# Projection units and two heads of the context product get a PSUM bank of their own in an eight-core attention and channel-mix kernel

## The edit

Bank 4 becomes a bank for units and "bursts". A unit is now single: it fills bank 4, ScalarE drains it if it is a key or query unit, VectorE if it is a value unit, and then it also adds the bias, which was a matmul with a row of ones before. Units are issued behind the iteration's second score half and ahead of its second context half (in segments' first and last iterations behind both), one per iteration in the first 64 and two in every four later. Score halves have banks 0 and 1, and 2 and 3, for themselves. The contexts of heads 0 to 5 collect in banks 5 to 7; those of heads 6 and 7 are made in a burst of 8 matmuls every fourth iteration in bank 4, drained by ScalarE into one of two small buffers, and GpSimd adds the two bursts of a segment; they are stored, or added to memory, by a DMA of their own. The usual form of the attention and the channel mix behind it now stand in the first branch. A few preparations of the start are reordered. SBUF is laid out anew to hold the bias as f32.

```diff
@@ unit_plan
-    early = [("V", c, p) for c in (0, 1) for p in range(4)]
-    early += [("Q", c, p) for c in (2, 3) for p in range(4)]
-    early += [("K", c, p) for c in (2, 3) for p in range(4)]
-    early += [("V", c, p) for c in (2, 3) for p in range(4)]
+    early = [("V", 0, i) for i in range(8)] + [("V", 1, i) for i in (1, 0, 3, 2, 5, 7, 4, 6)]
+    early += [("Q", c, i) for c in (2, 3) for i in range(8)]
+    early += [("K", c, i) for c in (2, 3) for i in range(8)]
+    early += [("V", c, i) for c in (2, 3) for i in range(8)]
     for n, u in enumerate(early):
-        after[2 * n + 1] = u
+        after[n] = u
     for blk in (1, 2):
         c0 = 2 * blk + 2
-        late = [(kind, c, p) for kind in "KV" for c in (c0, c0 + 1) for p in range(4)]
+        late = [(kind, c, i) for kind in "KV" for c in (c0, c0 + 1) for i in range(8)]
         for n, u in enumerate(late):
-            after[72 * blk + 4 * n + 1] = u
+            after[72 * blk + 4 * (n // 2) + 1 + n % 2] = u
...
+    burst_at = {4 * b + 11: b for b in range(NB)}
+    ustream = []
+    for n in range(NIT + LAG):
+        if n in burst_at:
+            ustream.append(("B", burst_at[n]))
+        if n in after:
+            ustream.append(after[n])
...
+    def bank4_free(e, key):
+        u = uidx[key]
+        if u:
+            last = ustream[u - 1]
+            if last[0] == "V":
+                e.wait_ge(s_uv, by_dve[last] + 1)
+            else:
+                e.wait_ge(s_ua, by_act[last] + 1)
@@ TensorE
-                e.matmul(bank(b), oneb[:], bvz[:, dh * 512:dh * 512 + 512], start=True, stop=False)
...
         def scores(n, hf):
-            b = begin(("S", n, hf))
+            b = 2 * hf
+            if n:
+                e.wait_ge(s_ex, 2 * n - 1 + hf)
...
+        def unit_now(kind, c, i):
+            bank4_free(e, (kind, c, i))
+            inputs_ready(c)
+            unit(kind, c, i, 4).then_inc(s_uf, 1)
+
+        def burst(b):
+            e.wait_ge(s_pr, 2 * b + 2)
...
+            bank4_free(e, ("B", b))
+            for g in (6, 7):
+                for m in range(4 * b, 4 * b + 4):
...
+                    r = e.matmul(ps[:, o:o + W], vN[half][:, kk * D + g * 128:kk * D + g * 128 + 128],
...
+            r.then_inc(s_uf, 1)
...
-            for g in range(hf * 4, hf * 4 + 4):
-                o = 2048 + (g // 2) * 512 + (g % 2) * W
+            for g in (range(4), range(4, 6))[hf]:
+                o = 2560 + (g // 2) * 512 + (g % 2) * W
...
                 scores(n, 0)
                 if m >= 0:
                     ctx(m, 0)
+                if n in burst_at:
+                    burst(burst_at[n])
                 scores(n, 1)
+                if n in after:
+                    unit_now(*after[n])
                 if m >= 0:
                     ctx(m, 1)
-            if n in after:
-                pair(*after[n])
+            if n in after and m >= 0 and m % KPB in (0, KPB - 1):
+                unit_now(*after[n])
@@ ScalarE
                 if n >= 2 * RING:
                     e.wait_ge(s_cx, 2 * (n - 2 * RING) + 2)
+                    e.wait_ge(s_uf, uidx["B", n // 4 - 3] + 1)
...
+            def bank4(key):
+                e.wait_ge(s_uf, uidx[key] + 1)
+                if key[0] != "B":
+                    unit_evict(*key, 4).then_inc(s_ua, 1)
+                    return
...
+                e.activation(c67[(s + second) % 2][:], bank(4, 2 * W), AF.Copy).then_inc(s_ua, 1)
...
                 exps(n, 0)
-                if j == 2 and b >= 1 and n - 1 not in after:
+                if j == 2 and b >= 1:
                     recip(b - 1)
+                if n in burst_at:
+                    bank4(("B", burst_at[n]))
                 exps(n, 1)
                 if j == 1 and b >= 1:
                     log_den(b - 1)
-                    if n in after:
-                        recip(b - 1)
-                if n in after:
-                    pair_evict(*after[n])
+                if n in after and after[n][0] != "V":
+                    bank4(after[n])
...
-        with e.If_ne(over, 0):
-            attention(True)
-        with e.Else():
-            attention(False)
...
+        with e.If_eq(over, 0):
+            attention(False)
+            channel_mix()
+        with e.Else():
+            attention(True)
+            channel_mix()
@@ VectorE
+            def values(n):
+                if n in after and after[n][0] == "V":
...
+                    e.tensor_tensor(vN[h][:, o:o + 512], bank(4), bvb[:, dh * 512:dh * 512 + 512],
+                                    op=OP.add).then_inc(s_uv, 1)
...
-                e.tensor_copy(cxo[:, 4 * W:8 * W], psap(3072, [[512, 2], [1, 2 * W]])).then_inc(s_ed, 1)
+                e.tensor_copy(cxo[:, 4 * W:6 * W], bank(7, 2 * W)).then_inc(s_ed, 1)
...
                 if j == 0 and 1 <= b <= NB:
                     sum1(b - 1, 1)
-                    sum23(b - 1)
+                    values(n - 1)
+                    sum2(b - 1)
+                    sum3(b - 1)
...
+                if j == 1:
+                    values(n - 1)
                 if j == 0 and b >= 2 and b - 2 < NB:
                     scale(b - 2, 1)
...
                 if j == 2 and b < NB:
                     sum1(b, 0)
+                    values(n - 1)
+                if j == 3:
+                    values(n - 1)
                 if j == 2 and 1 <= b <= NB:
                     scale(b - 1, 0)
@@ GpSimd
+        def add_67(s):
+            e.wait_ge(s_ua, by_act["B", 2 * s + 1] + 1)
+            e.tensor_tensor(c67[s % 2][:], c67[s % 2][:], c67[1 - s % 2][:], op=OP.add).then_inc(s_67, 1)
```

More of the change, by code:

```diff
@@ L32 @@
 BASE = 16512
-CONST_BYTES = 4096
+CONST_BYTES = 2368
 KV0 = BASE + CONST_BYTES
@@ L39 @@
 XT0 = XN0 + 4096
-QST0 = XT0 + 8192
-BVZ0 = QST0 + 2048
-A0 = BVZ0 + 2048
+BVB0 = XT0 + 8192
+A0 = BVB0 + 4096
 QSL0 = A0
@@ L47 @@
 CXO0 = D10 + 7296
-EG0 = CXO0 + 7296
+C670 = CXO0 + 5472
+EG0 = C670 + 3648
 MT0 = EG0 + 43776
@@ L133, in build_nc @@
     xt = [at("xt%d" % i, D, F32, XT0 + 4096 * i) for i in range(2)]
-    qst = [at("qst%d" % i, 512, BF16, QST0 + 1024 * i) for i in range(2)]
-    bvz = at("bvz", D, BF16, BVZ0)
+    qst = [at("qst%d" % i, 512, BF16, KV0 + 32768 + 14336 + 1024 * i) for i in range(2)]
+    bvb = at("bvb", D, F32, BVB0)
     qsl = at("qsl", 2 * GW, BF16, QSL0)
@@ L139, in build_nc @@
     d1 = at("d1", 16 * W, BF16, D10)
-    cxo = at("cxo", GW, F32, CXO0)
+    cxo = at("cxo", 6 * W, F32, CXO0)
+    c67 = [at("c67_%d" % i, 2 * W, F32, C670 + 1824 * i) for i in range(2)]
     eg = [at("eg%d" % i, 2 * GW, BF16, EG0 + 7296 * i) for i in range(RING)]
@@ L208, in build_nc @@
     s_lv, s_ra = sem("lnvar"), sem("rstda")
-    s_bz, s_fr, s_pw, s_flag = sem("bvz"), sem("fr"), sem("pow"), sem("flag")
+    s_fr, s_pw, s_flag = sem("fr"), sem("pow"), sem("flag")
+    s_sf, s_ex, s_uf, s_ua, s_uv = (sem("scores"), sem("exps"), sem("unitfilled"), sem("unitact"), sem("unitdve"))
+    s_67 = sem("sum67")
     s_fill, s_dr, s_half = sem("filled"), sem("drained"), sem("halffilled")
@@ L219, in build_nc @@
     s_rl, s_sq, s_sg, s_ml, s_fin = sem("relu"), sem("square"), sem("sigm"), sem("mul"), sem("fin")
[L223 to L224 removed]
+    start = [("T", t) for t in range(4)] + [("K", 0, 0), ("K", 0, 1)] + [("T", t) for t in range(4, 8)]
+    start += [("K", 1, 0), ("K", 1, 1), ("K", 0, 2), ("T", 8), ("K", 0, 3), ("K", 1, 2), ("K", 1, 3), ("G", 0)]
     start += [("Q", 0, p) for p in range(4)] + [("G", 1), ("QM",), ("Q", 1, 0), ("GG", 0), ("GG", 1)]
@@ L227, in build_nc @@
     after = unit_plan()
[L228 to L236, removed]
+    use = {key: u for u, key in enumerate(start)}
+    pair_no = {key: k for k, key in enumerate(key for key in start if key[0] in "KQ" and len(key) == 3)}
+    burst_at = {4 * b + 11: b for b in range(NB)}
[5 more added lines that the diff above has]
+            ustream.append(after[n])
+    uidx = {key: u for u, key in enumerate(ustream)}
+    by_act = {key: k for k, key in enumerate(key for key in ustream if key[0] != "V")}
+    by_dve = {key: k for k, key in enumerate(key for key in ustream if key[0] == "V")}
+    def bank4_free(e, key):
[6 more added lines that the diff above has]
+                e.wait_ge(s_ua, by_act[last] + 1)
     norm_at, stats_at, root_at = {}, {}, {}
@@ L266, in fbank_free @@
         elif n == 0:
-            e.wait_ge(s_dr, len(stream))
-        elif n <= 2:
+            e.wait_ge(s_ex, 2 * NIT)
+        elif n == 1:
+            e.wait_ge(s_ua, len(by_act))
+        elif n <= 3:
             e.wait_ge(s_ea, SEGS)
@@ L314, in unit @@
                                  wv[:, cj * D + dh * 512:cj * D + dh * 512 + 512],
-                                 start=False, stop=(cj == 7))
+                                 start=(cj == 0), stop=(cj == 7))
             else:
@@ L391, in scores @@
                 if s % NSL == 0:
-                    e.wait_ge(s_dr, use["K", 2 * blk + 1, 3] + 1)
+                    if blk == 0:
```

(141 more changed lines are left out.)

72 lines of the change are left out of this document (37 added, 35 removed).

## The computation

```
x: (4, 4096, 1024) f32, 8 heads of 128
h = layernorm(x)
q, k, v = h @ Wq + bq, h @ Wk + bk, h @ Wv + bv            # (b, n, 8, 128)
scores = einsum('bngh,bmgh->bnmg', q, k) / sqrt(1024)
probs  = softmax(scores, axis=-1)                          # over the 8 heads g, not over the keys
x = x + einsum('bnmg,bmgh->bngh', probs, v)
h = layernorm(x); hp = h shifted by one row
xr, xk = mu_r * h + (1 - mu_r) * hp, mu_k * h + (1 - mu_k) * hp
x = x + sigmoid(xr @ W_r.T) * (square(relu(xk @ W_k.T)) @ W_v.T)
```

## The kernel as it stood

| | before |
|---|---|
| median of 3 runs | 1272.03 us (1271.89 to 1275.28) |
| the profiled execution: its own time, its span | 1272.34 us, 1270.8 us (core 4, the slowest) |
| the eight cores' spans, granted clock | 1256.0 to 1270.8 us, 0.958 to 0.965 |
| busy: TensorE, VectorE, ScalarE, GpSimd | 1034.7, 870.5, 902.5, 59.5 us |
| 240 to 330 us (units every second iteration): TensorE, ScalarE busy | 80.7, 68.2 of 90 us |
| 420 to 560 us (units every fourth iteration) | 123.5, 123.7 of 140 us |
| chain that ended last | PE 45%, ACT 17%, DVE 14%, issue 12% |

### Its profile

How to read it: one execution, slowest core, us unless ns; L and a number is a source line. 1 busy time by engine, 2 the same in 40 slices (tenths; PEclk the granted TensorE clock), 3 DMA queues, 4 the chain that set the end, 5 groups by cost and what they waited for, 6 DMA issues and landing times.

```text
span 1270.8 us, 23163 instructions; the slowest of 8 cores (1256.0 to 1270.8 us)
## 1 busy us (share of the span) xinstructions
PE 1034.7 (81%) x7446; PEld 701.7 (55%) x7530; DVE 870.5 (68%) x917; ACT 902.5 (71%) x1190; POOL 59.5 (5%) x97
## 2 busy tenths in 40 slices
PE   4884787889987888888788898876788737999998
PEld 2452355555555665666565665665566535555554
DVE  5312466555579878788978777799798956665763
ACT  3553567777778898888889888998899834455542
POOL 2001000000000000000000000000000010000000
PEclk9897999999999999999999999999899968999999
DMA  9846056411136346548876623459465360344401
GB/s 284 268 38 64 6 123 131 102 54 50 43 97 155 84 102 83 102 86 143 137 107 71 113 48 67 65 80 256 66 149 105 68 155 1 100 131 130 138 35 67
DMA packets 110982, 130.39 MB, mean 103 GB/s; under 512 B 80304, under 2 KB 93760, under 8 KB 109904
## 3 DMA queue, kind: packets, MB, share of 16 engines
q1 hardware_dynamic: 106560, 97.36, 34.6%
q0 software_dynamic: 4304, 31.52, 13.5%
HBM read 82.64 MB, written 52.50 MB: 106 GB/s over the span
## 4 chain that ended last, share of the span: by engine, by line
PE 45%; ACT 17%; DVE 14%; issue 12%; DMA 6%; SPq 3%; POOL 1%; ACTq 1%; another core or an unknown queue 0%; DVEq 0%; POOLq 0%
PE ps L320 11%; ACT eg L609 10%; PE ps L313 9%; PE ps L395 7%; PE ps L413 7%; PE ps L490 4%; DMA qsl<-qd 3%; DVE eg L884 3%; PE ps L479 2%; PE ps L468 2%; DVE xr L979 2%; DVE xk L972 2%; DVE d L867 2%; SPq L1142 2%; DVE d L872 2%
## 5 line engine op out<-in xcount | busy, mean ns | idle before, releaser
L609 ACT ACTIVATE eg<-ps 128x912 bf16<-128x912 f32 x576 | 514.8, 932 | 25.8 <-PE ps L395 19.3
L395 PE MATMUL ps<-qsl,kT 128*128 128x228 bf16 x2304 | 321.4, 264 | 105.3 <-ACT eg L609 74.5
L395 PEld LDWEIGHTS ps<-qsl,kT 128*128 128x128 bf16 x2304 | 200.7, 98 | 200.4 <-issue 167.9
L413 PE MATMUL ps<-eg,vN 128*128 128x228 bf16 x2304 | 308.7, 265 | 2.7 <-DVE cxo L893 2.7
L884 DVE TENSOR_TENSOR eg<-eg,rr 128x3648 bf16<-128x3648 bf16 x144 | 295.1, 2050 | 7.2 <-ACT rr L620 7.2
L867 DVE TENSOR_TENSOR d<-eg 128x1824 bf16<-128x1824 bf16 x144 | 159.0, 1104 | 144.5 <-ACT eg L609 144.4
L413 PEld LDWEIGHTS ps<-eg,vN 128*128 128x128 bf16 x2304 | 227.5, 99 | 10.2 <-issue 3.1
L313 PE MATMUL ps<-wv,xnT 128*128 128x512 bf16 x502 | 122.8, 385 | 19.5 <-ACT eg L609 13.7
L320 PE MATMUL ps<-xnT,wk 128*128 128x512 bf16 x486 | 114.1, 388 | 24.6 <-ACT eg L609 15.1
L320 PEld LDWEIGHTS ps<-xnT,wk 128*128 128x128 bf16 x512 | 49.1, 99 | 83.3 <-issue 31.3
L877 DVE TENSOR_TENSOR den<-d 128x912 f32<-128x912 bf16 x72 | 79.8, 1108 | 12.3 <-DVE d L872 12.1
(11 more groups left out here) (100 smaller groups left out, 832.3 us busy)
## 6 DMA issues: line engine op xcount, KB each, us to landing
ctxd<-cxo POOLq DMA_DIRECT2D x27, 912.0 KB, 8.0
qsl<-qd SPq DMA_DIRECT2D x34, 456.0 KB, 6.9
xt<-x SPq DMA_DIRECT2D x24, 512.0 KB, 5.1
x<-x SPq DMA_DIRECT2D x17, 512.0 KB, 6.6
ctxd<-cxo SPq DMA_DIRECT2D x9, 912.0 KB, 5.0
out<-x SPq DMA_DIRECT2D x16, 512.0 KB, 2.7
cxi<-ctxd SPq DMA_DIRECT2D x9, 512.0 KB
xs<-x SPq DMA_DIRECT2D x8, 512.0 KB, 12.5
```

Of the source, the lines that this page charges most:

```text
L395: r = e.matmul(ps[:, o:o + W], kT[blk % 2][:, g * 1024 + kk * 128:g * 1024 + kk * 128 + 128], qsl[:, (s % 2) * GW + g * W:(s % 2) * GW + ( ...
L413: r = e.matmul(ps[:, o:o + W], vN[blk % 2][:, kk * D + g * 128:kk * D + g * 128 + 128], src[:, (m % 2) * GW + g * W:(m % 2) * GW + (g + 1) ...
L609: e.activation(eg[(n // 2) % RING][:, o:o + 4 * W], psap((u % 2) * 1024, [[512, 2], [1, 2 * W]]), AF.Exp, scale=1.0 / 32.0).then_inc(s_dr, 1)
```

## Expected

Attention sets the end: TensorE bounds the first 64 iterations, ScalarE the late ones. Terms -35, -38 and +13 make -60 us; a fifth given back for bank waits and about 2 us for branches leave some -47: 1225 us, 1204 to 1248.

## Measured

New time over old: 1.0652, so slower.

The changed kernel takes 1357.28 us, median of 4 runs (1355.32 to 1359.36), against 1272.76 us for the kernel before in the same comparison: a ratio of 1.0652, 95% interval 1.0624 to 1.0679. It is 85 us slower, where 47 us faster was forecast.

What follows compares the result with a forecast made beforehand.

Steps and rivals of the forecast that it cites:

- With a bank of their own the units no longer stop the scores.: Attention, iterations with units: units leave the score banks, so scores, exponentials and evictions no longer wait in turn; no own size.
- The late iterations, -38 us: The 128 iterations with late units become ScalarE bound, about 2.7 us each for 3.02: -38 us.
- The first 64 iterations, -35 us: First 64 attention iterations, dense units: from 4.05 to about 3.5 us each, TensorE bound, -35 us.
- The stretches without units, +13 us: The 96 attention iterations without units gain 0.14 us each for burst evictions on ScalarE: +13 us.
- The branches, -2 us: The change's branches: about 2 us taken for them in the forecast.
- The strongest way to the other side: VectorE drains value units behind 2.05 us scalings; half of 64 waiting returns 66 us, giving 1291 us; chance of slower 0.06.

## Looking back

### Why the prediction was wrong

The main cause of the measured outcome: the change hands the drain of value units from ScalarE to VectorE, which does it late, in the order of its program; the bank that value units share is full until then, TensorE waits in order, and the exponentials starve. The four stretches with value units went from 329.2 to 402.0 us, 72.8 of the 75.1 us by which all stages together grew (medians of the eight cores). With the drain back on ScalarE alone (and no value bias) they took 313.9 us, and the kernel went from 1.065 to 0.993 of the time before. With the drain left on VectorE, but first in its iteration and both scalings behind a drain, they took 354.4 us and the kernel 1.022 of the time before: the two stretches with two units in four iterations were then as short as before or shorter (97.5 and 91.1 us for 96.8 and 96.1), the two with a unit in every iteration were not (88.8 and 77.0 for 70.8 and 65.5).

Point by point:

- **"With a bank of their own the units no longer stop the scores."** This is the step that failed. The units left the banks of the scores, but not TensorE's program: a unit that waits for its bank stops all that stands behind it. In the kernel before, the drains of value units held TensorE ahead of the scores for 7.1 us in a whole run on core 7; in the changed one they held it for 88.9 us ahead of the next value unit. A bank takes away a conflict of space; the order in which the drain comes is another matter.
- **The late iterations, -38 us.** The forecast took ScalarE as full here: 2.41 us per iteration, 0.14 for bursts and 0.3 for key drains where there are any, about 2.7 on average. By kind it reads otherwise. Key units stay on ScalarE: 2.41 + 0.14 + 0.34 = 2.89 us forecast, 92.3 / 32 = 2.88 measured, but before it was 93.6 / 32 = 2.93 already: -1.3 us in each of two stretches. So nearly all of that gain was to come from the value units, just where the new wait arose: 96.8 and 96.1 us became 121.9 and 109.7.
- **The first 64 iterations, -35 us.** The forecast took them from 4.05 us each to about 3.5, with TensorE as the limit. The 4.05 was read from one window of 25 us that lay, on that core, over the last query units and the first key units; by kind it was 4.4, 4.2, 3.9 and 4.1. The 0.4 us for four score or context matmuls came from a row of their weight loads; the matmuls of that timeline start as far apart. The 3.5 was too low: where little held the units (keys) it measured 59.6 / 16 = 3.7. With value drains on ScalarE and more query buffers these iterations took 255.7 us against 265.1 before: -9.4. Even so, with most of the new waits gone, the term of -35 was nearly four times too large.
- **The query units.** Not in the forecast at all: +11.0 us. Their drain waits for the store of the buffer two units before, 13.0 us in the changed kernel and 9.2 before on core 7; with one bank that wait now holds the burst too, 11.1 us on that core. Four buffers instead of two gave back 9.1 us, and 14.2 when value drains were ScalarE's as well.
- **The stretches without units, +13 us.** They grew by 2.4: the drains of the bursts by ScalarE, 0.56 us each, found room, although the trace of before showed ScalarE busy for 24.5 of 25 us there.
- **The branches, -2 us.** The start of attention moved from 114.4 to 110.3 us and the part behind the attention from 264.7 to 262.8. The start also holds the reordered preparations, so the branch wasn't measured by itself.
- **The strongest way to the other side** named the mechanism, VectorE's program order, and gave it too little: half of the 64 value units behind one scaling of 2.05 us each, 66 us. The four value stretches lost 402.0 - 314.9 = 87 us against the run with ScalarE drains and four query buffers. Moving the scalings alone brought 13.6 us in one stretch and nothing in the other three; behind them stand sums that wait for two iterations' exponentials, statistics, and, at the start, a wait of 12 us for rows of x that no product of this iteration needs. A drain pays for everything that can stand ahead of it: on core 7 TensorE waited 30 times for one, 3.0 us on average and 13.6 at most, and not 2.05. And the chance of 0.06 was too low for a mechanism whose condition could be read from the diff.

From the slowest core before to the slowest after, the span grew by 85.9 us: 76.9 in the stretches with value units, 15.3 in that with query units, 8.4 in the other iterations, -12.5 at the start and -2.3 behind the attention. Not settled is how much of the first stretch is the load of x and how much the drain in each iteration: moving only the statistics was not tried. The load alone doesn't make the excess: with ScalarE's drains VectorE waited 20.44 us for x on core 7, and that stretch still took 68.5 us for 70.8 before.

### What to carry to other kernels

When work moves to an engine with free time, ask what stands ahead of it in that engine's program and what is held until it is done; busy shares don't tell (VectorE was busy for 72% of the worst stretch). A buffer that a fast engine refills at once should be drained by an engine that is in step with it, or first in the slower engine's turn, and not behind waits for loads. And size a gain by stage and kind: an average over key and value units hid that nearly the whole gain of the late iterations hung on the part that changed hands.

### What the hardware showed beside that

After its longest wait for a drain TensorE ran at half pace for a unit. The granted clock of the changed kernel on core 7 in the unit before the wait, the wait, the unit behind it and the next (length in us; busy us and instructions of TensorE, its weight loads, VectorE, ScalarE and GpSimd; granted clock; DMA share, GB/s):

```profile
111.50:113.30 1.80, 1.80 (x10) 0.85 (x11) 0.00 (x0) 0.94 (x2) 0.00 (x0) 1.00 0.70 98
113.30:127.70 14.40, 0.82 (x9) 0.58 (x7) 4.59 (x8) 1.75 (x2) 0.00 (x0) 0.65 0.47 45
127.70:131.10 3.40, 3.39 (x9) 1.17 (x10) 0.00 (x0) 0.00 (x0) 0.00 (x0) 0.50 0.00 0
132.50:134.30 1.80, 1.76 (x9) 0.84 (x10) 0.67 (x1) 1.41 (x4) 0.00 (x0) 1.00 0.00 0
```

At 0.50, the lower level of 1.2 GHz, eight matmuls of 512 columns took 3.57 us, at 1.00, that of 2.4 GHz, 1.89: this wait cost 1.7 us more than itself. The Trainium skill, page "TensorE: Matmul & The Clock Gate", section "What's actually happening", gives the same two levels and the lower one to an idle array; the trace agrees, by the 0.50 behind 14 us of nearly no matmul. Ten of the 64 value units of that core, each behind a wait of 2.8 to 13.6 us, took 2.8 to 3.6 us instead of 1.89, 14.5 us more in all; one behind a wait of 3.11 us took 1.89. The lower clock follows from the waits and adds to them, and is not the first cause: with ScalarE's drains the granted clock was 1.00 again in the three later value stretches, where it had been 0.90, 0.93 and 0.98.

VectorE's drain with the bias (128x512, f32 from PSUM plus f32 to bf16) took 687 ns, ScalarE's copy before 591. That difference, 0.1 us for each of 64, is not what was lost.
